# Moving the tensor-wide steps of a safe rounding from GpSimd to VectorE, in a fused attention and quantised FFN kernel

## The edit

Everything that GpSimd computed in the two roundings is computed by VectorE. An addition and subtraction of the same constant, two tensor_tensor instructions against a broadcast column on GpSimd, become one tensor_scalar with two operations. In the first loop seven GpSimd instructions a tile become five VectorE ones; in `stage2` six a quarter become four. In each of the left-out places of the diff stand the GpSimd additions and subtractions of CBIG or CMID that the new tensor_scalar replace, and the is_equal, which was VectorE's already. The waits between the two engines turn into waits on VectorE's own counter. GpSimd keeps its DMA issues. The guards for the reuse of `ihb`, `sqs`, `csc` and `h2` follow the new engine.

```diff
-                    P.emit("gpsimd", lambda g: g.tensor_tensor(
-                        out=sqs[:], in0=csc[:], in1=bc1(colD), op=ALU.mult),
-                        waits=[xq_guard, sqs_free, P.now("g")], inc="g")
...
+                    P.emit("vector", lambda v: v.tensor_scalar(
+                        out=sqs[:], in0=csc[:], scalar1=colD[:], scalar2=None,
+                        op0=ALU.mult),
+                        waits=[xq_guard, sqs_free, P.now("v")], inc="v")
+                    P.emit("vector", lambda v: v.tensor_scalar(
+                        out=csc[:], in0=sqs[:], scalar1=CBIG, scalar2=CBIG,
+                        op0=ALU.add, op1=ALU.subtract),
+                        waits=[P.now("v")], inc="v")
+                    P.emit("vector", lambda v: v.tensor_scalar(
+                        out=sqs[:], in0=sqs[:], scalar1=CMID, scalar2=CMID,
+                        op0=ALU.add, op1=ALU.subtract),
+                        waits=[P.now("v")], inc="v")
...
-                    P.emit("gpsimd", lambda g: g.tensor_tensor(
+                    P.emit("vector", lambda v: v.tensor_tensor(
                         out=ixb[:], in0=ixb[:], in1=sqs[:], op=ALU.mult),
...
-                    P.emit("gpsimd", lambda g: g.tensor_tensor(
+                    P.emit("vector", lambda v: v.tensor_tensor(
                         out=ixb[:], in0=ixb[:], in1=csc[:], op=ALU.add),
...
...
+                    P.emit("vector", (lambda hq_, o_: lambda v: v.tensor_scalar(
+                        out=o_, in0=hq_, scalar1=CMID, scalar2=CMID,
+                        op0=ALU.add, op1=ALU.subtract))(h2qA, gvq),
+                        waits=[sw2_ready, P.now("v")], inc="v")
...
...
+                    P.emit("vector", (lambda hq_: lambda v: v.tensor_scalar(
+                        out=hq_, in0=hq_, scalar1=CBIG, scalar2=CBIG,
+                        op0=ALU.add, op1=ALU.subtract))(h2qA),
+                        waits=[arel, P.now("v")], inc="v")
-                    P.emit("gpsimd", (lambda o_, ia_: lambda g: g.tensor_tensor(
+                    P.emit("vector", (lambda o_, ia_: lambda v: v.tensor_tensor(
                         out=ia_, in0=ia_, in1=o_, op=ALU.mult))(gvq, ihap),
-                        waits=[ubf_guard[ring], k2_done, P.now("g")], inc="g")
-                    P.emit("gpsimd", (lambda hq_, ia_: lambda g: g.tensor_tensor(
+                        waits=[P.now("v")], inc="v")
+                    P.emit("vector", (lambda hq_, ia_: lambda v: v.tensor_tensor(
                         out=ia_, in0=ia_, in1=hq_, op=ALU.add))(h2qA, ihap),
-                        waits=[P.now("g")], inc="g")
-                    h2rel[par][qq] = (h, P.now("g"))
-                ih_q = P.now("g") if safe else P.now("v")
+                        waits=[P.now("v")], inc="v")
+                    ubf_guard[ring] = P.now("v")
+                    h2rel[par][qq] = (h, P.now("v"))
+                ih_q = P.now("v")
```

More of the change, by code:

```diff
@@ L287, in build_nc @@
                     bbP_guard = P.now("v")
-                    def bc1(col, off=0, pitch=1):
-                        return bass.AP(col[:].tensor, off,
-                                       [[pitch, 128], [0, D]])
-                    P.emit("gpsimd", lambda g: g.tensor_tensor(
-                        out=sqs[:], in0=csc[:], in1=bc1(colD), op=ALU.mult),
-                        waits=[xq_guard, sqs_free, P.now("g")], inc="g")
-                    P.emit("gpsimd", lambda g: g.tensor_tensor(
-                        out=csc[:], in0=sqs[:], in1=bc1(cbigmid, 0, 2), op=ALU.add),
-                        waits=[xnb_done, P.now("g")], inc="g")
-                    P.emit("gpsimd", lambda g: g.tensor_tensor(
-                        out=csc[:], in0=csc[:], in1=bc1(cbigmid, 0, 2), op=ALU.subtract),
-                        waits=[P.now("g")], inc="g")
[L300 to L305, removed]
+                    P.emit("vector", lambda v: v.tensor_scalar(
[10 more added lines that the diff above has]
+                        waits=[P.now("v")], inc="v")
                     P.emit("vector", lambda v: v.tensor_scalar(
@@ L308, in build_nc @@
                         op0=ALU.is_equal),
-                        waits=[P.now("g"), P.now("v")], inc="v")
-                    k_done = P.now("v")
-                    P.emit("gpsimd", lambda g: g.tensor_tensor(
+                        waits=[P.now("v")], inc="v")
+                    P.emit("vector", lambda v: v.tensor_tensor(
                         out=ixb[:], in0=ixb[:], in1=sqs[:], op=ALU.mult),
-                        waits=[bbP_guard, k_done, P.now("g")], inc="g")
-                    sqs_gguard = P.now("g")
-                    P.emit("gpsimd", lambda g: g.tensor_tensor(
+                        waits=[P.now("v")], inc="v")
+                    sqs_gguard = P.now("v")
+                    P.emit("vector", lambda v: v.tensor_tensor(
                         out=ixb[:], in0=ixb[:], in1=csc[:], op=ALU.add),
-                        waits=[P.now("g")], inc="g")
-                    csc_gguard = P.now("g")
-                ix_done = P.now("g") if safe else P.now("v")
+                        waits=[P.now("v")], inc="v")
+                    csc_gguard = P.now("v")
+                ix_done = P.now("v")
                 for src_t, is_xn in ((xnb, True), (ixb, False)):
```

## What the kernel has to compute

```python
def act_quant(x):
    scale = 127.0 / jnp.clip(jnp.max(jnp.abs(x), axis=-1, keepdims=True), 1e-05)
    return jnp.clip(jnp.round(x * scale), -128, 127) / scale

def bit_linear(x, w):            # weight_quant(w): mean-scaled, rounded to -1, 0, 1
    return jnp.einsum('bsd,hd->bsh', act_quant(x), weight_quant(w))

def ffn(x, w1, conv_w, conv_b, w2):
    h = bit_linear(x, w1)                        # 1024 -> 4096
    h = depthwise_conv1d(h, conv_w, conv_b) + conv_b   # 3 taps along the tokens
    h = silu(h)
    return bit_linear(h, w2)                     # 4096 -> 1024

xn = layernorm(x)                                # x: (8, 4096, 1024) float32
out = x + causal_attention(xn, W_Q, W_K, W_V) + ffn(xn, w1, conv_w, conv_b, w2)
```

## Where the time went without the edit

| what | before |
|---|---|
| time, median of 2 runs | 7520.64 us (7491.87 to 7549.42) |
| profiled execution, its own time | 7474.37 us |
| its span on the slowest core | 7472.8 us |
| busy PE / DVE / ACT / POOL | 2498.6 / 3435.4 / 1013.9 / 2384.6 us |
| busy 0 to 940 us: DVE / POOL | 301.09 / 452.92 us |
| busy 2950 to 7473 us: DVE / POOL | 2546.52 / 1800.00 us |
| chain that ended last: DVE / POOL / PE | 31% / 26% / 23% of the span |
| L341 DVE copies ahead of the second transposes | 0.75 us for the two |
| L1241, L1247, L1256 ACT in one quarter | 1.06, 1.30 (two), 1.47 us (two) |
| start to start of the VectorE operations of the convolution | 1.33 us, of which 1.23 busy |
| mean granted TensorE clock, the whole span | 0.705 of full speed |

### Profiler output for the unedited kernel

How to read it: one execution, slowest core, us unless ns; L and a number is a source line. 1 busy time by engine, 2 the same in 40 slices (tenths; PEclk the granted TensorE clock), 3 DMA queues, 4 the chain that set the end, 5 groups by cost and what they waited for, 6 DMA issues and landing times.

```text
span 7472.8 us, 44624 instructions; the slowest of 8 cores (7458.4 to 7472.8 us)
## 1 busy us (share of the span) xinstructions
PE 2498.6 (33%) x11579; PEld 1271.3 (17%) x11579; DVE 3435.4 (46%) x3741; ACT 1013.9 (14%) x1291; POOL 2384.6 (32%) x1289
## 2 busy tenths in 40 slices
PE   0000057766762113233233233233233232232332
PEld 0000023323331102022022022021021121121120
DVE  3333310122113665565555555655655655655655
ACT  1111122211110000101101100110111111111111
POOL 4545410000001000523533533443434344235235
PEclk9999998878776555666566566566566566666666
DMA  1000012300002241000000000000000000000000
GB/s 24 25 26 25 26 57 74 104 26 17 13 12 88 92 151 45 17 8 11 7 18 11 7 14 15 7 11 18 7 11 18 7 11 18 7 11 18 7 11 6
DMA packets 100228, 202.28 MB, mean 27 GB/s; under 512 B 43056, under 2 KB 59536, under 8 KB 95888
## 3 DMA queue, kind: packets, MB, share of 16 engines
q0 software_dynamic: 36928, 149.06, 6.4%
q1 hardware_dynamic: 63056, 50.37, 2.2%
HBM read 149.04 MB, written 50.35 MB: 27 GB/s over the span
## 4 chain that ended last, share of the span: by engine, by line
DVE 31%; POOL 26%; PE 23%; issue 7%; DMA 6%; ACT 5%; DVEq 1%; POOLq 0%; ACTq 0%; SPq 0%
PE psM L984 6%; POOL ihb L1295 5%; PE psPV L618 4%; POOL ihb L1298 4%; POOL scr L1279 3%; DVE scr L1107 3%; PE psS L541 3%; PE pj L396 3%; POOL h L1290 3%; POOL scr L1276 3%; POOL h L1287 3%; PE psM L1197 2%; DVE h L1074 2%; DVE scr L1031 2%; DVE scr L1041 2%
## 5 line engine op out<-in xcount | busy, mean ns | idle before, releaser
L1197 PE MATMUL psM<-w2qT,ihb 128*128 128x512 bf16 x2048 | 737.6, 539 | 1382.0 <-POOL ihb L1298 1382.0
L1276 POOL TENSOR_TENSOR scr<-h,cbigmid 128x1024 f32<-128x1024 f32 x128 | 247.6, 1935 | 2348.8 <-DVE h L1228 2334.5
L984 PE MATMUL psM<-ixw,w1qT 128*128 128x260 bf16 x4096 | 619.9, 325 | 519.2 <-DVE h L1001 335.8
L1263 DVE SCALAR_TENSOR_TENSOR ihb<-ihb,ubf 128x1024 bf16<-128x1024 bf16 x128 | 357.3, 2791 | 572.7 <-ACT ihb L1256 572.7
L984 PEld LDWEIGHTS psM<-ixw,w1qT 128*128 128x128 bf16 x4096 | 469.1, 116 | 673.2 <-issue 539.0
L1197 PEld LDWEIGHTS psM<-w2qT,ihb 128*128 128x128 bf16 x2048 | 257.1, 130 | 1856.1 <-issue 1802.7
L1001 DVE TENSOR_TENSOR h<-psM,sxb 128x260 f32<-128x260 f32 x512 | 219.4, 428 | 519.2 <-PE psM L984 485.7
L1087 ACT ACTIVATE h<-h 128x4096 f32<-128x4096 f32 x32 | 116.7, 3646 | 2369.7 <-DVE h L1074 2369.7
L1139 PE MATMUL psX<-identf,scr 128*128 128x128 f32 x32 | 14.3, 446 | 1200.7 <-DVE scr L1131 1200.7
L1295 POOL TENSOR_TENSOR ihb<-ihb,scr 128x1024 bf16<-128x1024 bf16 x128 | 380.2, 2970 | 37.3 <-DVE scr L1282 23.3
L1282 DVE TENSOR_SCALAR scr<-scr 128x1024 f32<-128x1024 f32 x128 | 300.4, 2347 | 199.1 <-POOL scr L1279 195.7
(11 more groups left out here) (145 smaller groups left out, 4659.8 us busy)
## 6 DMA issues: line engine op xcount, KB each, us to landing
scr<-w POOLq DMA_DIRECT2D x64, 512.0 KB, 3.7
scr<-w POOLq DMA_DIRECT2D x32, 1024.0 KB, 5.8
xin<-x POOLq DMA_DIRECT2D x32, 512.0 KB, 3.8
xres<-x POOLq DMA_DIRECT2D x32, 512.0 KB, 3.8
out<-xres SPq DMA_DIRECT2D x32, 512.0 KB, 2.6
ixw<-ixT_s POOLq DMA_DIRECT2D x16, 516.0 KB, 5.9
ixT_s<-ixstg SPq DMA_DIRECT2D x32, 256.0 KB, 6.0
qT_s<-spst SPq DMA_DIRECT2D x64, 128.0 KB, 1.8
```

The costliest lines, as they stand in the source:

```text
L984: P.emit("tensor", (lambda h2_, di_, ps_, rhs_: lambda t: t.matmul(bass.AP(ps_[:].tensor, 0, [[260, 128], [130, 2], [1, 130]]), w1qT[:, H ...
L1197: P.emit("tensor", (lambda: lambda t: t.matmul(psM2[:, 512 * hf_:512 * (hf_ + 1)], ihb[:, 1024 * r_ + 128 * hq_:1024 * r_ + 128 * (hq_ + 1 ...
L1263: P.emit("vector", (lambda r_: lambda v: v.scalar_tensor_tensor(out=ihb[:, 1024 * r_:1024 * (r_ + 1)], in0=ihb[:, 1024 * r_:1024 * (r_ + 1 ...
L1276: P.emit("gpsimd", (lambda hq_, o_: lambda g: g.tensor_tensor(out=o_, in0=hq_, in1=bc2(cbigmid, 1, 2), op=ALU.add))(h2qA, gvq), waits=[pm, ...
```

## A guess before measuring

The prediction took GpSimd to bound both loops where the change acts. Savings of 300 us in stage2 and 275 us in the first loop, 575 us off 7474 to 7520, gave about 6920 us, range 6840 to 7060.

## Timing with the edit

New time over old: 0.9186, so faster.

The kernel after takes 6912.62 us (median of 11 runs, 6842.83 to 6985.01) against 7498.10 us before (10 runs on the same chip, 7483.96 to 7558.32). The ratio is 0.9186, 95% interval 0.9146 to 0.9226: faster by 8.1%. The ratio is worked out over the executions in the chip's fast state alone, and is not the quotient of the two medians, 0.922.

The account below looks back on a forecast made before the run.

Parts of the forecast that it names:

- a sum of 575 us: Whole kernel: 300 us from stage2 plus 275 us from the first loop, off 7474 to 7520 us.
- A quarter of 12.1 us on VectorE: In stage2, a quarter done by VectorE alone lasts 12.1 us in all, against 14.45 us on GpSimd.
- The wait for ScalarE: In a stage2 quarter, ScalarE's three steps still follow the scaling, the same 4.46 us of waiting.
- the sign step freed of GpSimd: In a stage2 quarter, the sign step takes an estimated 1.25 us with GpSimd idle, against 2.81 beside a busy GpSimd.
- the five other operations: In a stage2 quarter, three tensor_scalar at 0.69 us and two tensor_tensor at 1.23 us follow the sign step.
- 2.35 us a quarter, over 128 quarters 300 us: In stage2, the shorter quarter saves 2.35 us each, 300 us over 128 quarters.
- 6.8 us a tile, 215 us: First loop: the stretch from the sign step ends near 529.9 instead of 536.67, 6.8 us a tile, 215 over 32 tiles.
- 60 us for the load: First loop: the next tile's load no longer queues behind GpSimd's arithmetic; the 1.76 to 2.2 us wait at L211 goes.
- the bound of this loop: First loop: GpSimd was taken to bound it where the change acts, as in stage2.
- A somewhat lower TensorE clock: As matmuls come closer together, it could give back some tens of microseconds in the pair's first matmul.
- The other side: Moved operations cost VectorE 2.81 us each, six a quarter: quarter 23.2 us, kernel near 8600 us; chance of slower 0.01.

## Review

### Why the prediction was right, and which of its steps were off

The main cause of the measured 8.1%: in both loops the safe rounding was the serial path, GpSimd did it at 1.9 to 3.0 us an instruction of 128x1024, and VectorE does it at 1.23 us for a tensor_tensor and 0.69 us for a tensor_scalar that carries an addition and a subtraction at once. Neither half of that explains the gain alone: with all work on VectorE but the pairs left as two tensor_tensor the kernel took 7482.18 us, the time of before (the first loop 164 us shorter, the last 108 us longer, the rest lost to a lower clock on some cores), and with the pairs fused but left on GpSimd, 7234.58 us; with both it took 6912.62 us. A quarter of the second quantisation lasts 14.45 us before, 15.78 us moved only, 12.93 us fused only and 12.06 us with both. The reason is in two durations. The fused instruction costs VectorE 0.69 us, as much as any one-operation tensor_scalar and little over half of one tensor_tensor; on GpSimd it costs 3.7 to 4.0 us, where the two single ones cost 4.2 to 4.4. How much of VectorE's gain is fusing and how much is the form, a tensor_scalar in place of a tensor_tensor, no run separates. An estimate, from 1.33 us start to start for a tensor_tensor and 0.80 for a tensor_scalar on VectorE: a pair takes 2.66 us as two tensor_tensor, would take 1.60 as two tensor_scalar of one operation, and takes 0.80 fused, so that the form would be worth somewhat more than the fusing.

The Trainium skill's page "VectorE: DVE Perf Modes", section "Mode 2×_2P", says that a tensor_scalar between SBUF tiles can read its tensor through both ports and give two results a cycle, and that a tensor_tensor cannot. This trace agrees: 0.694 us beside 1.226 us for the same 1024 float32 elements a partition.

Point by point:

- The forecast was 6920 us, by a sum of 575 us; the medians differ by 585 us. That it came out that close is in part luck, as two errors met: the path gained more than forecast, 634 us on a core with an undisturbed middle (299 in the first loop, 335 in the last), and some cores gave time back in between. Where no pair of cores ended 40 us behind the others, the kernel after took 6843 to 6860 us and the one before 7469 to 7487, some 630 us apart.
- A quarter of 12.1 us on VectorE: it is 12.06 us. The wait for ScalarE (4.46 forecast, 4.44 measured), the sign step freed of GpSimd (1.25 forecast, 1.23 measured) and the five other operations were each right to 0.03 us.
- "2.35 us a quarter, over 128 quarters 300 us" was mis-sized: 335 us. The 14.45 us are the period of GpSimd at its shortest, and ahead of a tile's first quarter stood VectorE's scaling of 1.23 us and a gap that the period does not hold, while the new 12.06 us do hold it. One tile's stretch from its first scaling to the start of its last VectorE operation shows it: 5171.31 - 5105.62 = 65.7 us before, 5180.32 - 5125.60 = 54.7 us after. Over all 32 tiles such stretches sum to 2105 us before and 1760 after on core 0, so 10.8 us a tile instead of 4 x 2.35 = 9.4. Of the 1.4 us more, the head of 1.50 us is one part, and the quarters, on average 58.5 us for the four before and 48.3 after instead of 57.8 and 48.4, another 0.8; 1.0 us was lost again at the tile's end (the clock, below). That is 345 us over 32 tiles, of which 10 came back elsewhere in the loop, 4 of them in longer waits for the loads of `ixw` (183.8 to 187.9 us in all).
- "6.8 us a tile, 215 us" in the first loop, and 60 us for the load: right in size. The forecast also calls GpSimd the bound of this loop, which it was not: busy 452.92 of 940 us, it stood on a serial path with the other engines, and the sum rests on that path. From the sign step to the second transposes it was 7.6 us (309.00 - 301.38) where 8.0 were forecast, since only the first of the two copies at L334 stands ahead of the transposes. The wait for the load fell from 80.2 us in all to 14.4 us, all of it before the first tile. The whole loop gained 299 to 308 us on the cores, not 275.
- "A somewhat lower TensorE clock ... some tens of microseconds in the pair's first matmul": the size was right, the place was wrong. The pairs' first matmuls kept their time (619.9 us busy in all before, 618.6 after). In the last loop the clock was lost in the matmuls of each tile's last quarter, which stand on the serial path: 16 of them took 5.10 us at a granted clock of 0.70 before, and 6.21 us at 0.57 after, in the two tiles of the point above. From the end of the rounding to the tile's last VectorE operation it was 5.72 us on average before (core 1) and 6.70 after (core 0), 31 us over 32 tiles, though the mean clock of the whole loop hid it (0.63 and 0.64). More was lost in the projections and the attention, which the change leaves alone: 63 us on core 4 (0.88 instead of 0.94, 0.72 instead of 0.74). With the change in `stage2` alone that loss appeared too (454.7 us of projections at 0.78 on core 4, 383.6 us at 0.95 on core 2), though the first loop was the old one, so an earlier or denser start is not needed for it. It came more often with the faster first loop: a pair of cores ended 40 us or more behind the fastest pair in 9 of 12 executions of the kernel after, in 4 of 13 of the kernel before. The cause is open.
- The other side, 2.81 us for each operation and 8600 us, did not come. Every moved tensor_tensor took 1.23 us: the long sign step of before belonged to GpSimd's company, and that left with the work.

The two halves also add up: with the first loop alone changed the kernel took 7221.91 us, with `stage2` alone 7165.66 us; their gains against the 7482.09 us of before in the same runs are 260 and 316 us, together 577, and both at once gave 585 against the 7498.10 us of their own runs.

### What to carry to other kernels

When work moves to another engine, price each instruction in the form it will have there: the move alone was worth 0% and the fusing alone 3.6%, and both 8.1%, because a two-operation tensor_scalar takes VectorE 0.69 us where two tensor_tensor take 2.45, but takes GpSimd 3.7 to 4.0 us where its two take 4.2 to 4.4. When an engine's period is compared with a chain on another engine, compare from one and the same event at a tile's start to one at its end, or the head that one period leaves out is lost from the sum. And take the bounds of the stages from every core: a slowest core can carry a loss in stages that the change never touched.

### What the runs showed of the hardware that was not expected

GpSimd's tensor_scalar with two operations takes nearly as long as two instructions: 3.63 us at least for 128x1024 float32 (4.04 and 3.69 us on average in the last loop), against 1.89 us for one of its tensor_tensor, which has a tensor input more, and 0.69 us for VectorE's same instruction. No run has a GpSimd tensor_scalar of one operation.

Before the change VectorE's is_equal beside GpSimd took its own time on top of GpSimd's whole instruction. From the timeline of the kernel before:

```profile
5006.83 1.90 POOL L1287 TENSOR_TENSOR h<-h,cbigmid 128x1024 f32<-128x1024 f32 x1
5006.86 2.42 DVE L1282 TENSOR_SCALAR scr<-scr 128x1024 f32<-128x1024 f32 x1 [1.92 <-POOL scr L1279]
```

GpSimd ended at 5008.73, and VectorE ended 0.55 us later, having shown 2.42 us where it takes 0.69 alone. The Trainium skill's page "SBUF — State Buffer", section "SBUF: two separate sides", says that the port pair these two share is an exclusive lock held for a whole instruction. This trace agrees.

The granted clock in dense matmul stretches has a third level between the two of 1.2 and 2.4 GHz: in the projections of the kernel with `stage2` alone changed, core 4 and core 2 in a stretch of 80 us each, PE busy 99% of both:

```profile
1180.00:1260.00 80.00, 79.47 (x301) 33.10 (x305) 0.00 (x0) 22.69 (x38) 0.00 (x0) 0.81 0.04 12
...
1180.00:1260.00 80.00, 79.58 (x365) 36.21 (x372) 0.00 (x0) 27.48 (x46) 0.00 (x0) 1.00 0.14 48
```

301 matmuls against 365, at 0.81 against 1.00 of 2.4 GHz. The Trainium skill's page "TensorE: Matmul & The Clock Gate" names in its section "Seeing it yourself" a peak-current limit that holds a whole die at 13/16, that is 0.81. The level agrees. The extent does not: cores 6 and 7 are on core 4's die, and their projections took 383.6 and 384.1 us in the same run, 0.95 on core 6 and 1.00 in this stretch. The measurement decides: here the loss came in pairs of cores.
